# First batch's retention threaded through the second batch's cross-attention, in one block

### What does this kernel compute?

```python
# cross-attention
ex, eother = ix @ W.T + b, iother @ W.T + b
attn = softmax(einsum('bld,bmd->blm', ex, eother), axis=-1)
aligned = einsum('blm,bmd->bld', attn, iother)
# retention
q, k, v = heads(x @ Wq + bq), heads(x @ Wk + bk), heads(x @ Wv + bv)
q, k = rotary_xpos(q, k)              # x*(cos*s) + swap_of_neighbours(x)*(sin*s)
ret = einsum('bhqk,bhkd->bhqd', einsum('bhqd,bhkd->bhqk', q, k) * mask, v)
ret = (ret - mean(ret, (2, 3))) / sqrt(var(ret, (2, 3)) + GN_EPS) * gn_w + gn_b
attn_out = silu(x @ Wg + bg) * concat(ret) @ Wo + bo
# layer
x = x + xattn(layernorm(x), ctx_1024)
x = x + attn_out(layernorm(x))
x = x + ffn(layernorm(x))             # experts
```

### Which lines change?

The two blocks become one function, `attention`. Every engine has a program of slots n, one per unit of the cross-attention; a retention tile has 18 steps. Tiles 0 to 3 start in slots 70, 80, 90 and 100 (`early`), their gates, group norm and output projection lie in slots 110 to 128. Tiles 4 to 7 follow the last unit, eight steps apart (`late`), with two sets of work buffers and banks. VectorE does the swap, the decay and all low parts of the masked scores; GpSimd keeps the addition of the output bias and the issue of loads. q and k are transposed by DMA. The context buffers hold one chunk in place of two and are filled in quarters of 256 KB. The loop of pairs covers batch 0 only; batch 1 is unrolled.

```diff
-        used = cross_attention(nc, t, shared, Arena(arena_t, ARENA))
-        nc.clear_and_free_semaphores(list(used.values()))
-        nc.all_engine_barrier()
-        used = retention(nc, t, shared, Arena(arena_t, ARENA))
+        used = attention(nc, t, shared, Arena(arena_t, ARENA))
...
+    FIRST, PERIOD = 70, 10
+    LATE = 8
+    STEPS = 18
+    LATE_SLOTS = LATE * (LT - 1) + STEPS
...
+    BANKS = ((2, 3, 6, 7), (0, 1, 4, 5))
...
+    def early(n, step):
+        for r in reversed(range(STEPS)):
+            i, rest = divmod(n - FIRST - r, PERIOD)
+            if rest == 0 and 0 <= i < LT:
+                step(i, r)
+    def late(m, step):
+        for r in reversed(range(STEPS)):
+            i, rest = divmod(m - r, LATE)
+            if rest == 0 and 0 <= i < LT:
+                step(LT + i, r)
...
 # SyncE
+                if r in (5, 6):
+                    h = HALVES[r - 5]
+                    sp.wait_ge(sem[f"{h}_lo"], i + 1)
...
+                    sp.dma_start_transpose(turned_t[place(i)][h], flat[place(i)][h])\
+                        .then_inc(sem[f"{h}_t{i % 2}"], 16)
...
 # GpSimd
+            def t_load(c, k):
+                if c:
+                    pool.wait_ge(sem["ct_hi"], (c - 1) * KD + k + 1)
+                    pool.wait_ge(sem["ct_lo"], (c - 1) * KD + k + 1)
+                pool.dma_start(ctx_t[:, k, :], t["ctx_t"][c][:, k, :]).then_inc(sem[f"ct_in{k}"], 16)
...
 # ScalarE
+                if r == 3:
+                    high(i, "q")
+                if r == 5:
+                    high(i, "k")
+                if r == 6:
+                    v_high(i)
+                if r in (9, 10):
+                    s_high(i, 2 * (r - 9))
+                if r == 13:
+                    result(i)
+                if r == 16 and i % QT < LAST:
+                    state_high(i)
...
 # VectorE
+            def swap(i, h):
...
+                for o in range(2):
+                    dve.tensor_tensor(a[:, :, o], b[:, :, 1 - o], c[:, :, o], ALU.mult)\
+                       .then_inc(sem[f"{h}_swap"], 1)
...
+                if r in (1, 3):
+                    h = HALVES[r // 2]
+                    biases(i, h)
+                    cosine(i, h)
+                if r in (2, 4):
+                    h = HALVES[r // 2 - 1]
+                    swap(i, h)
+                    turn(i, h)
+                if r == 5:
+                    biases(i, "v")
+                    low(i, "q")
+                if r == 6:
+                    low(i, "k")
+                if r == 7:
+                    v_low(i)
+                if r in (8, 9):
+                    mask(i, 2 * (r - 8))
+                if r in (10, 11):
+                    s_low(i, 2 * (r - 10))
+                if i % QT < LAST:
+                    if r == 11:
+                        grow(i)
+                    if r == 15:
+                        decay(i)
+                    if r == 17:
+                        state_low(i)
+                if r == 14:
+                    tile_stats(i)
...
 # TensorE
+                if r < 3:
+                    project(i, "qkv"[r])
+                if r == 7:
+                    scores(i)
+                if r == 10 and i % QT < LAST:
+                    growth(i)
+                if r == 12:
+                    values(i)
...
+                early(n, step)
+                if n in (110, 111, 113, 114):
+                    gates(n - 110 if n < 112 else n - 111)
+                if n == 116:
+                    head_means(0)
+                if 124 <= n < UNITS:
+                    out(n - 124)
...
+                if isinstance(i, int):
+                    guest(PAIR * i + j)
```

More of the change, by code:

```diff
@@ L127, in norm_stats, with norm_mean @@
     dve.bn_stats(s["stats"][:, i, :], s["X"][:, i, :]).then_inc(sem["ln_stats"], 1)
-def norm_scale(dve, s, sem, tiles, done=0, group=0):
+def norm_mean(dve, s, sem, tiles, done=0):
     cols = slice(tiles[0], tiles[-1] + 1)
@@ L235, in cross_attention, with over @@
     recip, recip_s = arena.take([TILES]), arena.take([TILES])
-    zeros = arena.take([D])
-    acc = XN
+    bg, gn_w, gn_b = (arena.take([GROUPS]) for _ in range(3))
+    hstats = arena.take([GROUPS, QT * 6])
+    hmv = arena.take([GROUPS, 2])
+    sums = arena.take([2, GROUPS])
+    means = arena.take([2, GROUPS])
+    sq, hvar, hstd, hrstd, gscale, gshift, tmp = (arena.take([GROUPS]) for _ in range(7))
+    def over(at):
+        a = Arena(arena.tensor, arena.words)
+        a.at = at
+        return a
+    q32 = over(at_prob).take([4, SEQ])
+    zeros = over(at_bo).take([D])
+    one, two, three_, four = over(at_raw_w), over(at_qt), over(at_t), over(at_n)
+    table = [one.take([4, D]), three_.take([4, D])]
+    work = [one.take([4, D]), three_.take([4, D])]
+    flat = [{h: two.take([2 * D], F16) for h in HALVES}, {h: four.take([2 * D], F16) for h in HALVES}]
+    turned_t = [{h: two.take([2 * GROUPS, P], F16) for h in HALVES}, {h: four.take([2 * GROUPS, P], F16) for h in HALVES}]
+    v = [v_first, over(at_prob).take([2, D], F16)]
+    late_n = over(at_raw_n)
+    s_late = [(late_n.take([GH, D], F16), late_n.take([GH, D], F16)),
+              (four.take([GH, D], F16), four.take([GH, D], F16))]
+    gate = [work[0], over(at_pt).take([GROUPS, SEQ])]
+    late_t = over(at_raw_t)
+    gated_hi = [late_t.take([GROUPS, SEQ], F16), s_late[0][0]]
+    gated_lo = [late_t.take([GROUPS, SEQ], F16), s_late[0][1]]
+    acc = ret = XN
     bank = s["banks"]
@@ L273, in steps @@
             slot(0, j)
-        with engine.Fori(1, PAIRS - 1) as i:
+        with engine.Fori(1, PAIRS // 2 - 1) as i:
             for j in range(PAIR):
                 slot(i, j)
-        for j in range(PAIR + 1):
-            slot(PAIRS - 1, j)
+        for i in range(PAIRS // 2 - 1, PAIRS):
+            for j in range(PAIR):
+                slot(i, j)
+        slot(PAIRS - 1, PAIR)
     def within_turns(i, place):
@@ L328, in _ @@
+            for m in range(LATE_SLOTS):
+                late(m, step)
         @block.gpsimd
@@ L401, in query_high, with high @@
                     act.wait_ge(sem["q"], n + 1)
-                    act.activation(qt_hi[:, d, b * SEQ:(b + 1) * SEQ], q32[:, d, :], ACT.Copy)\
-                       .then_inc(sem["q_hi"], 1)
+                    act.activation(qt_hi[b][:, d, :], q32[:, d, :], ACT.Copy).then_inc(sem["qt_hi"], 1)
+            def high(i, h):
+                act.wait_ge(sem[f"{h}_turn"], i + 1)
+                b = before(i)
+                if i == 0:
+                    act.wait_ge(sem["score"], HALF)
+                if i == 5:
+                    act.wait_ge(sem["av"], UNITS)
+                if b is not None:
+                    act.wait_ge(sem[f"{h}_t{b % 2}"], 16 * (b // 2 + 1))
+                    if h == "k" and b % QT < LAST:
+                        act.wait_ge(sem["growth"], states(b) + 1)
+                act.activation(flat[place(i)][h][:, 0:D], work[place(i)][:, 2 + HALVES.index(h), :], ACT.Copy)\
+                   .then_inc(sem[f"{h}_hi"], 1)
@@ new lines, in v_high, with s_high @@
+            def v_high(i):
+                act.wait_ge(sem["v_b"], i + 1)
+                if i == 5:
+                    act.wait_ge(sem["av"], UNITS)
+                if before(i) is not None:
+                    act.wait_ge(sem["pv"], before(i) + 1)
+                act.activation(v[place(i)][:, 0, :], work[place(i)][:, 0, :], ACT.Copy).then_inc(sem["v_hi"], 1)
+            def s_high(i, first):
+                if first == 0:
+                    if i == 0:
+                        act.wait_ge(sem["exb_psum"], BATCH)
+                    if i == 4:
+                        act.wait_ge(sem["cn_lo"], UNITS)
+                    if i == 5:
+                        act.wait_ge(sem["av"], UNITS)
+                    if before(i) is not None:
+                        act.wait_ge(sem["pv"], before(i) + 1)
+                for j in (first, first + 1):
+                    act.wait_ge(sem["masked"], GH * i + j + 1)
+                    act.activation(weights_s(i)[0][:, j, :], work[place(i)][:, j, :], ACT.Copy)\
+                       .then_inc(sem["s_hi"], 1)
@@ new lines, in _ @@
+            for m in range(LATE_SLOTS):
+                late(m, step)
+                if m == 7:
+                    gates(1)
+                if m in (34, 37):
+                    for i in ((0, 1) if m == 34 else (2, 3)):
+                        norm_high(act, s, MOE_BANKS[0], moe, i, i)
+            head_root(1)
+            group_scale(1)
+            gated_high(1, range(GROUPS))
+            norm_root(act, s, moe, (4, 5), 1)
+            norm_root(act, s, moe, (6,), 2)
+            for i in (4, 5):
+                norm_high(act, s, MOE_BANKS[1], moe, i, i)
@@ new lines, in biases @@
+            def biases(i, h):
+                z, b = place(i), before(i)
+                if i == 0 and h == "q":
+                    dve.wait_ge(sem["bias_in"], 16)
+                    dve.wait_ge(sem["w_lo"], KD * N_W)
```

(229 more changed lines are left out.)

1168 lines of the change are left out of this document (444 added, 724 removed).

### What does the profiler show before the change?

The page is one execution under the profiler, slowest core; times in us unless marked ns, Lnnn a source line. Parts: engine busy times, 40 slices in busy tenths (PEclk is TensorE's granted clock), DMA queues, the critical chain, the costliest instruction groups (busy, mean ns, idle before and its releaser), DMA issues. The chain is left out here.

```text
span 1316.4 us, 22848 instructions
## 1 busy us (share of the span) xinstructions
PE 1235.0 (94%) x7502; PEld 655.4 (50%) x7502; DVE 964.3 (73%) x1987; ACT 677.1 (51%) x1411; POOL 170.8 (13%) x181
## 2 busy tenths in 40 slices
PE   7889999999999999999999679878599999999998
PEld 3434444444444444444444344443467666666664
DVE  6588777777777777777778688797887576656567
ACT  4565454544544545545444223343367666666661
POOL 1100000000000000000000155440460000000022
PEclk9999999999999999999999889888699999999999
DMA  7265655646555464555643700000476576656663
GB/s 289 79 187 128 184 147 148 171 117 183 131 160 166 125 179 120 172 156 139 175 120 69 280 1 1 1 1 1 165 269 234 220 263 231 227 181 247 251 208 123
DMA packets 170960, 205.65 MB, mean 156 GB/s; under 512 B 141175, under 2 KB 141687, under 8 KB 153760
## 3 DMA queue, kind: packets, MB, share of 16 engines
q1 hardware_dynamic: 158416, 125.52, 33.2%
q0 software_dynamic: 12496, 79.51, 16.8%
HBM read 158.53 MB, written 14.16 MB: 131 GB/s over the span
## 5 line engine op out<-in xcount | busy, mean ns | idle before, releaser
L72 PE MATMUL bank<-arena_sb 128*128 128x512 f16 (+2 forms) x1840 | 635.2, 346 | 12.8 <-DVE arena_sb L476 5.3
L73 PE MATMUL bank<-arena_sb 128*128 128x512 f16 (+2 forms) x1840 | 635.0, 346 | 0.0
L74 PE MATMUL bank<-arena_sb 128*128 128x512 f16 (+2 forms) x1840 | 634.8, 346 | 0.0
L72 PEld LDWEIGHTS bank<-arena_sb 128*128 128x128 f16 (+1 forms) x1840 | 180.1, 98 | 176.3 <-issue 10.9
L74 PEld LDWEIGHTS bank<-arena_sb 128*128 128x128 f16 (+1 forms) x1840 | 180.2, 98 | 157.4 <-issue 0.8
L73 PEld LDWEIGHTS bank<-arena_sb 128*128 128x128 f16 (+1 forms) x1840 | 180.2, 98 | 155.9 <-issue 0.6
L446 ACT ACTIVATE arena_sb<-arena_sb 128x1 f32<-128x1 f32 x128 | 26.0, 203 | 322.6 <-DVE arena_sb L642 322.6
L607 DVE SCALAR_TENSOR_TENSOR XN_sb<-XN_sb,arena_sb,bank 128x512 f32 (+1 forms) x128 | 95.6, 747 | 108.6 <-PE bank L74 106.8
L1751 DVE SCALAR_TENSOR_TENSOR arena_sb<-arena_sb 128x512 f16<-128x512 f32 x256 | 158.0, 686 | 17.8 <-ACT arena_sb L1610 11.0
L619 DVE SCALAR_TENSOR_TENSOR arena_sb<-arena_sb 128x512 f16<-128x512 f32 x128 | 88.1, 688 | 19.1 <-ACT arena_sb L455 18.1
L337 POOL DMA_DIRECT2D arena_sb<-ctx_t x32 | 17.1, 534 | 575.5 <-DVE arena_sb L482 563.4
(11 more groups left out here) (219 smaller groups left out, 1233.3 us busy)
## 6 DMA issues: line engine op xcount, KB each, us to landing
arena_sb<-fc SPq DMA_DIRECT2D x64, 1024.0 KB, 5.1
arena_sb<-ctx_t POOLq DMA_DIRECT2D x32, 1024.0 KB, 5.4
arena_sb<-ctx_n POOLq DMA_DIRECT2D x32, 1024.0 KB, 7.8
arena_sb<-w POOLq DMA_DIRECT2D x5, 1024.0 KB, 9.7
disp<-arena_sb SPq DMA_DIRECT2D x16, 256.0 KB, 3.1
arena_sb<-disp SPq DMA_DIRECT2D x7, 512.0 KB, 5.8
expert_out<-arena_sb SPq DMA_DIRECT2D x7, 512.0 KB, 3.3
arena_sb<-arena_sb SPq DMA_TRANSPOSE x128, 3.1
```

Of the source, the lines that this page charges most:

```text
L72: pe.matmul(out, left_hi, right_hi, start=first, stop=False)
L73: pe.matmul(out, left_hi, right_lo, start=False, stop=False)
L74: return pe.matmul(out, left_lo, right_hi, start=False, stop=last)
```

### What were the times without the change?

| | us |
|---|---|
| median of three runs | 1319.23 |
| the profiled execution's own time | 1318.3 |
| span of the profile | 1316.4 |
| TensorE matmul (PE) busy | 1235.0 (94%) |
| VectorE (DVE) busy | 964.3 (73%) |
| ScalarE (ACT) busy | 677.1 (51%) |
| GpSimd (POOL) busy | 170.8 (13%) |
| mean granted TensorE clock | 0.974 of full |

### What happened to the run time?

Slower: a run takes 3.2% more time than it did.

The changed kernel takes 1364.75 us (1361.57 to 1368.27, four runs) against 1321.45 us for the kernel before: a ratio of 1.0318, 95% interval 1.0263 to 1.0373. It is slower by 3%. The profiled execution took 1361.57 us, its span is 1359.8 us.

The account below looks back on a forecast made before the run. TensorE was taken to bound the cross-attention, VectorE and its chain the retention. Threading 70 us plus stalls 12 makes 82; with 121 behind the last unit, 203 against 209, a gain of 6: 1313 us, between 1292 and 1335.

Parts of the forecast that it names:

- What threading costs TensorE: Batch 0's retention in the cross-attention: projection, gate and output matmuls 12.9 us a tile, the rest about 4.5; 17.5 x 4 = 70 us.
- Stalls in those slots: Merged cross-attention slots: VectorE's guests, 17 to 20 us a tile, fill nine tenths of its free time; 12 us added.
- strongest way to the other side: Batch 1's slots become bound by VectorE and the transposes' latency; each of 58 slots grows 0.4 us, about 1336 us.
- Behind the last unit: Half a retention remains after the cross-attention's last unit: 27, 60 and 34 us, together 121 us.
- the ramp: After the last unit, the time to the first values of the remaining retention: 27 us.
- three more tiles: After the last unit, the remaining retention tiles following the first values, near 20 us each: 60 us.
- the tail: End of the remaining retention, with group norm, output and layer norm: 34 us.
- the tile term: Each retention tile after the last unit stays near 20 us, three of them 60 us.
- the chain: The retention's own chain, named with VectorE (36.3 of 40 us busy) as what bounds the retention.
- VectorE's load: After the last unit, VectorE takes swaps (0.35 us each) and decay, loses contention with GpSimd; load stays near 17 us a tile.

### Why was the prediction wrong?

The forecast was 1313 us, 1292 to 1335, with a gain of 6 us as the likeliest case; the kernel took 1364.75 us and lost 43. The main cause is a collision of DMAs: GpSimd issued 1 MB of rotary tables for the next tile within 2 us of the DMA transpose of q, and in three of the four tiles of the merged part the transposes of q and k then took 7 to 19 us to land instead of 3 to 5; and the in-order TensorE stood before the tile's scores with all the units behind it. Issuing the tables of the merged part three slots later, with nothing else changed, brought the time from 1364.75 to 1320.02 us. Most of the cost needs both, the transposes and the whole burst: with the transposes on TensorE the kernel took 1312.88 us, with plain copies in their place (the transposition left out) 1329.34, with half of the tables left out 1315.42. Whether it is the transposing or the small packets in which a transpose moves its bytes (1056 for 256 KB, against 144 for a copy), no run shows.

- **What threading costs TensorE: right, a little high.** The forecast put 17.5 us a tile, 70 us in all, on a stretch where TensorE is never idle. In the kernel with the later tables the last unit ends 71.5 us later than before (798.5 against 727 us), with 6 us of waiting in it, so the work itself is about 65 us.
- **Stalls in those slots: the step that failed.** The forecast added 12 us, for VectorE being nine tenths full. VectorE was nearly that full (67.8 of 80 us between 480 and 560 us) but held TensorE up for only 2.0 us once the tables were moved; TensorE was busy for 79.6 of those 80 us. With the tables where the change has them the last unit came another 43.5 us later (115 less 71.5). Of these, 35.5 us are idle time, all of it in the waits before the scores (37.8 against 2.2 us). In the other 8 us TensorE was busy for longer (395.5 against 387.5 us) with the same matmuls, which started 0.43 instead of 0.215 us apart for 3 to 4 us after each long standstill. So the term of 12 us measured 49.5: the 6 us of waiting above and these 43.5. The stalls came from a wait that the forecast did not look at: "the transposes by DMA take only TensorE work away". The forecast's strongest way to the other side named the transposes' latency, but spread it over 58 slots at 0.4 us each and gave 1336 us; in fact it was three standstills, of 12.5, 17.3 and 6.8 us.
- **What was readable before.** The full diff shows both halves of the collision: the tables of the next tile wait for the swap of k, which is step 4, and the transposes are steps 5 and 6. It also shows that the tables are now loaded tile by tile into one place, where the kernel before loaded them at the start of its retention. The Trainium skill says, in Advanced Engine Details and Errata, under X-Bar Transpose (TRN2), that transpose DMAs are as fast as regular ones. Alone, this case bears that out in part: a transpose of 256 KB landed in 3.2 us, faster than a context load of 256 KB (4.0 to 4.2) but slower than a plain copy between the same buffers (2.3 to 2.9). Beside the burst it does not: the first tile's q and k landed in 11.2 and 17.3 us as transposes and in 6.8 and 6.2 as copies, and the measurement decides.
- **Behind the last unit: 121 us forecast, 138 measured.** Counted from the first values matmul of each tile, the ramp took 39 us instead of 27, three more tiles 61 instead of 60, and the tail 38 instead of 34. The collision is in this part too: with the tables of tiles 6 and 7 held back until the transposes of tiles 4 and 5 had landed, the ramp took 32 us, the three tiles 56, the tail 38, and the part 127. So the tile term came out near its measured size partly by luck, since the collision had added about 5 us to it. What stays above the forecast is in the ramp and the tail. In that kernel TensorE still waits 19.8 us for transposes that land in 3.1 to 3.3 us, and with the transposes on TensorE the part took 124 us. The forecast named VectorE and the chain as the limits of this part, from 40 us in which VectorE was busy for 36.3; over the whole retention of the kernel before it was busy for 170.3 of 209 us, and here for 91.5 of 127. The chain is the limit that the runs bear out.
- **VectorE's load: right in kind, a size slightly off.** Without GpSimd beside it, additions of 1150 ns fell to 693 and low parts of 1174 ns to 684, as forecast; the swap cost 0.42 us instead of 0.35. It paid for the work taken over: 964.6 us busy against 964.3. The Trainium skill says, in SBUF — State Buffer, under SBUF: two separate sides, that VectorE and GpSimd share a pair of ports which is locked for a whole instruction, and that a VectorE operation with two SBUF inputs meets it when the GpSimd operation reads SBUF. The traces agree: beside GpSimd the operations with two SBUF inputs took 1150 to 1174 ns, those with one input from a PSUM bank 682, and with GpSimd gone the same additions and low parts take 684 to 693.

With both collisions removed the design takes 1306.6 us, 1.2% less than the kernel before (interval 0.9 to 1.4%): the plan of the change was sound, and the moment at which the tables were issued made it a loss.

### What carries over to other kernels?

When a transfer is put on the path of an in-order engine, ask what else is in the DMA queues at that slot, not only how long the transfer takes alone: a load may be off the path and still set the landing time of what is on it. A load whose buffer comes free one step before a critical transfer should be held back until that transfer has landed, if its consumer is several slots away (here six). In this trace, a DMA share above 1 at 102 to 139 GB/s with all compute engines nearly idle was the sign; the wait may be labelled "issue", and the timeline of the issuing engines then names it.

### What did the runs show of the hardware that was not expected?

- A DMA transpose of 256 KB landed in 3.1 to 3.3 us alone, and q's and k's in 3.3 to 5.0 us beside the context loads and a unit's transpose. With q's and k's transposes on TensorE, a unit's that met the 1 MB burst took at most 10.2 us; with the tables three slots later, up to 11.6 and 14.9 us in two kernels. q's and k's that met the burst took 4.5 to 19.0 us.
- In the standstill the DMA engines were full (share 1.16 to 1.20) and moved 102 to 105 GB/s; plain copies of the same bytes at the same place moved 283 GB/s.
- The issue itself was held up: SyncE's transpose issues, normally 1.23 us, took 3.76, 4.11 and 7.19 us in that stretch.
- After TensorE had stood still for 12.5 us, its matmuls of 512 columns started every 0.43 us, the lower clock level of 1.2 GHz, for about 4 us before they returned to every 0.215 us.
